# Row sums on VectorE, late transposes, and half of the first factor block summed by accumulating DMAs

### Which function is being tuned?

```python
# x, ctx: (4, 1024, 1024); factors: (8, 1024, 1024); mask, bias: rows
def quant(x):                       # fp8 e4m3, one scale for the whole tensor
    scale = 448.0 / jnp.maximum(jnp.max(jnp.abs(x)), 1e-12)
    return jnp.clip(x * scale, -448, 448).astype(float8_e4m3fn).astype(float32) / scale

x = x + einsum('bmk,bkn->bmn', quant(layernorm(x)), quant(ctx)) + mask
x = x + einsum('btd,rde->bte', layernorm(x), factors) / sqrt(8) + bias
```

### What does the change do?

Twelve of the 32 row sums go to VectorE as plain reductions, and the scale of the deviations is adapted to sums instead of means. The normalised x tiles are kept untransposed; TensorE transposes them behind the maximum of x, through three PSUM buffers, and ScalarE writes the scaled copy from PSUM, so VectorE's copies go. All tiles of the quantisation take one path: the tiles of the early path lose the separate floor, and GpSimd's three subtractions move to VectorE. The stream order puts x further forward, and the ring's two aliased slots lie in another buffer. Of the first factor block, the second four tiles are summed by accumulating DMAs in front of those of the second block, the first four by TensorE (three) and VectorE (one). GpSimd issues the DMAs ahead of the bias additions. The scalars of the second layer norm are computed for groups of tiles. All order lists are new.

```diff
-NF = KT
+NF = KT // 2
+Q = 2
-STREAM = list('xxx' + 'cxx' * 6 + 'cx' + 'c' * 9)
+STREAM = list('xcxxx' + 'cxxx' * 4 + 'c' * 11)
+SUM_VECTOR = [2 * u + 1 for u in range(X_UNITS) if u % 4 != 3]
+LN_GROUPS = [[0], [1, 2], [3, 4], [5, 6], [7]]
-PIECES = [[(0, 3), (3, 3), (6, 2)], [(0, 2), (2, 4), (6, 2)]]
+PIECES = [[(0, 3), (3, 1), (4, 4)], [(0, 2), (2, 4), (6, 2)]]
 VECTOR_ORDER = """
...
+    round.c7 less.c6 less.c7 round.x3 add.0 less.x3 add.1 inverse.0 add.2 fours.3 round.x4 twos.3
+    less.x4 round.x5 inverse.1 low.0 add.3 less.x5 add.4 round.x6 low.1 less.x6 ftop.0 add.5 fscale.0
+    inverse.2 low.2 round.x7 less.x7 flow.00 flow.01 flow.02 low.3 add.6 add.7 low.4 inverse.3
...
 POOL_ORDER = """
-    bias.0 rank.1 rank.2 bias.1 rank.3 rank.4 bias.2 rank.5 bias.3 rank.6 bias.4 bias.5 rank.7 bias.6
-    bias.7
+    rank.01 rank.02 rank.03 rank.04 rank.05 rank.06 rank.07 rank.11 rank.12 bias.0 rank.13 bias.1
+    rank.14 rank.15 rank.16 bias.2 bias.3 bias.4 rank.17 bias.5 bias.6 bias.7
...
+        fsum0 = stage[:, 2, 0:KT // 2 * BW].rearrange("p (k n) -> p k n", n=BW)
+        fsum1 = stage[:, 3, :].rearrange("p (k n) -> p k n", n=BW)
+        turn_ps = [ps_t, ps_att[0], ps_att[1]]
...
+            sp.wait_ge(sum_act, len(SUM_SCALAR))
             for f in range(NF):
+                if f >= 2:
+                    wait_used(len(REST) - ST + f - 2)
                 sp.dma_start(f_slot(f)[0], fac[f]).then_inc(f_arrival(f)[0], 16)
+            for cb in range(CB):
+                wait_used(len(REST) - ST + 2 + cb)
+                for h in range(HALVES):
+                    sp.dma_start(half(cb, h), (fac_early, fac_ranks)[cb][0, h]).then_inc(fs_first[cb][h], 16)
...
+            def add_rank(cb, r):
                 for h in range(HALVES):
                     if r == 1:
+                        po.wait_ge(fs_first[cb][h], 16)
                     else:
+                        po.wait_ge(fs_in[cb][h], 16 * (r - 1))
+                    po.dma_start(half(cb, h), (fac_early, fac_ranks)[cb][r, h], accum_op=ALU.add) \
+                        .then_inc(fs_in[cb][h], 16)
...
+            def row_sum(c):
+                src, arrival = x_tile(c)
+                dve.wait_ge(*arrival)
+                dve.tensor_reduce(xsum[:, c:c + 1], src, AX_X, ALU.add).then_inc(sum_dve, 1)
...
-            def take_xn(t):
-                dve.wait_ge(xnt_done, t + 1)
-                dve.tensor_copy(xnT[:, t, :], ps_t[:, :]).then_inc(xnt_taken, 1)
...
+            def scale_x(t):
+                if t == 0:
+                    act.wait_ge(sx_ready, 1)
+                act.wait_ge(xnt_done, t + 1)
+                act.activation(xnT[:, t, :], turn_ps[t % 3][:, :], ACT.Copy, scale=col(SX)).then_inc(xy_done, 1)
...
+            def transpose_x(t):
                 pe.wait_ge(xn_done, t + 1)
+                if t == 1:
+                    pe.wait_ge(max_done, NT)
+                if t >= 3:
+                    pe.wait_ge(xy_done, t - 2)
+                transpose(turn_ps[t % 3], xnT[:, t, :]).then_inc(xnt_done, 1)
```

More of the change, by code:

```diff
@@ L52 @@
 REST = [(w, u) for w, u in ORDER if u >= OWN_U]
[L54 to L61, removed]
-PIECES = [[(0, 3), (3, 3), (6, 2)], [(0, 2), (2, 4), (6, 2)]]
+SUM_VECTOR = [2 * u + 1 for u in range(X_UNITS) if u % 4 != 3]
+SUM_SCALAR = [c for c in range(NT) if c not in SUM_VECTOR]
+LN_GROUPS = [[0], [1, 2], [3, 4], [5, 6], [7]]
+QSEQ = ([('x', t) for t in range(3)] + [('c', k) for k in range(KT)] + [('x', t) for t in range(3, TB)])
+PIECES = [[(0, 3), (3, 1), (4, 4)], [(0, 2), (2, 4), (6, 2)]]
 NP = len(PIECES[0])
@@ L69 @@
 SCALAR_ORDER = """
[L70 to L74, removed]
@@ L76 @@
+    offset.c3 yc.4 yx.7 offset.c4 yc.5 yc.6 yc.7 offset.c5 offset.c6 offset.c7 offset.x3 offset.x4
+    offset.x5 square.0 square.1 norm.0 square.2 high.0 bound.00 norm.1 offset.x6 norm.2 high.1
+    bound.01 bound.02 offset.x7 square.3 square.4 high.2 fhigh.00 fhigh.01 norm.3 fhigh.02 norm.4
+    high.3 square.5 high.4 square.6 norm.5 square.7 norm.6 high.5 norm.7 high.6 bound.10 bound.11
+    bound.12 high.7 fhigh.10 fhigh.11 fhigh.12
 """
 VECTOR_ORDER = """
-    floor.c0 round.c0 round.c1 less.c0 round.c2 round.c3 round.c4 fours.3 less.c1 less.c2 round.c5
@@ L79 @@
[L79 to L83, removed]
@@ new lines @@
+    cabs.12 cabs.13 top.31 xtop.0 cabs.14 cabs.15 xmax.0 xscale.0 cabs.16 cabs.17 cabs.18 cabs.19
+    cabs.20 cabs.21 cabs.22 cabs.23 round.x0 cabs.24 cabs.25 cabs.26 cabs.27 cabs.28 cabs.29 cabs.30
+    cabs.31 ctop.0 round.x1 cscale.0 less.x0 round.x2 less.x1 alpha.0 round.c0 less.x2 round.c1
+    round.c2 less.c0 less.c1 round.c3 less.c2 round.c4 less.c3 round.c5 less.c4 less.c5 round.c6
+    round.c7 less.c6 less.c7 round.x3 add.0 less.x3 add.1 inverse.0 add.2 fours.3 round.x4 twos.3
+    less.x4 round.x5 inverse.1 low.0 add.3 less.x5 add.4 round.x6 low.1 less.x6 ftop.0 add.5 fscale.0
@@ L96 @@
-    second.12 second.13 second.14 second.15 second.16 second.17
+    turnx.0 spreadx.0 turnx.1 turnx.2 turnx.3 turnx.4 turnx.5 turnx.6 spreadc.0 ranks.0 ranks.1
+    turnx.7 chunk.0 third.0 chunk.1 third.1 third.2 ranks.2 third.3 chunk.2 chunk.3 third.4 chunk.4
+    third.5 chunk.5 chunk.6 third.6 chunk.7 third.7 product.3 turn.0 product.4 turn.1 product.5 turn.2
+    spread.0 product.6 turn.3 product.7 turn.4 second.00 second.01 turn.5 second.02 second.03 turn.6
+    second.04 second.05 turn.7 spread.1 second.06 second.07 second.10 second.11 second.12 second.13
@@ L97 @@
+    second.14 second.15 second.16 second.17
 """
@@ L107, in run_order @@
             steps[what](QSEQ.index((operand[0], int(operand[1:]))))
-        elif what in ('bound', 'fhigh', 'flow', 'second', 'result'):
+        elif what in ('bound', 'fhigh', 'flow', 'second', 'result', 'rank'):
             steps[what](*(int(d) for d in operand))
@@ L157, in build @@
         sc = sb("sc", [P, 31], F32)
-        ln = sb("ln", [P, TB, 6], F32)
+        ln = sb("ln", [P, 6, TB], F32)
         def col(i):
             return sc[:, i:i + 1]
-        (EPS, CTOP, CG, XTOP, XG, SW, SWD, SX, ACD, ALPHA, AC, Z, S0, W, TMP, TMP2, WARM, FTOP,
-         SXD) = range(19)
-        FLOOR_NEG, FLOOR_POS = 29, 30
+        (EPS, CTOP, CG, XTOP, XG, SW, SX, ACD, ALPHA, AC, Z, S0, W, TMP, TMP2, FTOP) = range(16)
         FG, FB, FP2, FS, BETA = ([19 + 5 * cb + i for cb in range(CB)] for i in range(5))
         def ln_col(t, i):
-            return ln[:, t, i:i + 1]
+            return ln[:, i, t:t + 1]
         L_SUM, L_SSQ, L_SD, L_R, L_TA, L_NMR = range(6)
@@ L181, in build @@
         x_in = [sem(f"x_in{u}") for u in range(OWN_U)]
+        x_first = [sem(f"x_first{j}") for j in range(UNIT)]
         c_in = [sem(f"c_in{u}") for u in range(OWN_U)]
@@ L184, in build @@
         hl_in = [sem(f"hl_in{s}") for s in range(2)]
-        fo_in = [sem(f"fo_in{s}") for s in range(OWN_U)]
-        sum_done, dev_done, max_done, cabs_done = (sem(n) for n in ("sum_done", "dev_done", "max_done", "cabs_done"))
+        sum_act, sum_dve, dev_done, max_done, cabs_done = (
+            sem(n) for n in ("sum_act", "sum_dve", "dev_done", "max_done", "cabs_done"))
         dve_step = sem("dve_step")
@@ L191, in build @@
         z_ready, sw_ready, sx_ready = sem("z_ready"), sem("sw_ready"), sem("sx_ready")
[L192 to L196, removed]
+        xn_done, xnt_done, masked = (sem(n) for n in ("xn_done", "xnt_done", "masked"))
+        xy_done, cy_done, d_done, rounded, q_dve = (
+            sem(n) for n in ("xy_done", "cy_done", "d_done", "rounded", "q_dve"))
+        fs_first = [[sem(f"fs_first{cb}{h}") for h in range(HALVES)] for cb in range(CB)]
+        fs_in = [[sem(f"fs_in{cb}{h}") for h in range(HALVES)] for cb in range(CB)]
         ones_ready = sem("ones_ready")
-        third_done, floor_ready = sem("third_done"), sem("floor_ready")
-        above_floor, floored_act = sem("above_floor"), sem("floored_act")
+        third_done = sem("third_done")
         att_done, x1_done, sq_done, sd1_done, scale_done = (
@@ L230, in c_tile @@
             return tile('c', c)
-        f_slots = [(f[:, :, :, :].rearrange("p c k n -> p (c k n)").bitcast(F32), hl_in[i], 0)
+        f_slots = [(f[:, :, :, :].rearrange("p c k n -> p (c k n)").bitcast(F32), (hl_in[i], 16))
                    for i, f in enumerate((f_hi, f_lo))]
-        f_slots += [(stage[:, i, :], st_in[i], len(REST) // RING) for i in range(ST)]
-        f_slots += [(ctxo[:, i, :], fo_in[i], 0) for i in range(OWN_U)]
-        F_AGAIN = len(f_slots) - 2
+        f_slots += [(stage[:, i, :], (st_in[i], 16 * (len(REST) // RING + 1))) for i in range(2)]
         def f_slot(f):
-            return f_slots[f if f < len(f_slots) else f - F_AGAIN]
+            return f_slots[f]
         def f_arrival(f):
-            _, arrived, before = f_slot(f)
-            return arrived, 16 * (before + (1 if f < len(f_slots) else 2))
+            return f_slots[f][1]
         def f_sums(cb, p):
@@ L252, in f_sums, with half @@
             if cb == 1:
```

(153 more changed lines are left out.)

150 lines of the change are left out of this document (49 added, 101 removed).

### What does the profiler show before the change?

The page is one execution under the profiler, slowest core; times in us unless marked ns, Lnnn a source line. Parts: engine busy times, 40 slices in busy tenths (PEclk is TensorE's granted clock), DMA queues, the critical chain, the costliest instruction groups (busy, mean ns, idle before and its releaser), DMA issues.

```text
span 246.0 us, 2168 instructions; the slowest of 8 cores (239.0 to 246.0 us)
## 1 busy us (share of the span) xinstructions
PE 118.7 (48%) x696; PEld 84.0 (34%) x696; DVE 183.8 (75%) x253; ACT 139.4 (57%) x219; POOL 58.5 (24%) x49
## 2 busy tenths in 40 slices
PE   0000113543320001002613998399648999859995
PEld 0000102422310000002400366335323889747884
DVE  0167568999899699999999999999999753370211
ACT  2699909899999921400897704795376780530000
POOL 1000493768600000030610000324344634000000
PEclk9999999999999999999975699779995999997999
DMA  6999999999988999999993800078899998110111
GB/s 184 272 326 316 271 348 345 322 345 349 342 282 288 318 338 346 325 342 337 366 341 99 318 3 0 0 136 151 151 173 172 162 173 168 44 44 21 45 62 45
DMA packets 10665, 53.33 MB, mean 217 GB/s; under 512 B 1184, under 2 KB 3232, under 8 KB 5536
## 3 DMA queue, kind: packets, MB, share of 16 engines
q1 hardware_dynamic: 8640, 45.88, 56.2%
q0 software_dynamic: 2016, 7.34, 17.3%
HBM read 51.12 MB, written 2.10 MB: 216 GB/s over the span
## 4 chain that ended last, share of the span: by engine, by line
DVE 41%; DMA 25%; PE 19%; issue 6%; ACT 4%; SPq 2%; ACTq 0%; DVEq 0%
PE ps_f L791 16%; DMA xqT<-x_rest 12%; DVE cmx L508 8%; DMA stage<-x_rest 8%; DMA stage<-c_rest 5%; DVE xo L628 3%; DVE ctxo L549 3%; DVE wq L284 3%; DVE xqT L284 3%; PE ps_att L726 3%; DVE xnT L549 2%; DVE dscr L541 2%; DVE xnT L552 2%; ACT f_hi L399 1%; DVE ln L639 1%
## 5 line engine op out<-in xcount | busy, mean ns | idle before, releaser
L702 PE MATMUL ps_t<-ident,nbuf 128*128 128x128 f32 x128 | 24.9, 359 | 59.5 <-POOL nbuf L355 29.6
L791 PE MATMUL ps_f<-f_hi,xnT 128*128 128x256 f16 x256 | 44.7, 279 | 3.5 <-DVE f_lo L681 2.6
L702 PEld LDWEIGHTS ps_t<-ident,nbuf 128*128 128x128 f32 x128 | 20.3, 187 | 63.9 <-issue 57.6
L726 PE MATMUL ps_att<-wq,xqT 128*128 128x512 bf16 x112 | 33.6, 462 | 14.7 <-DVE wq L285 7.3
L513 DVE TENSOR_REDUCE sqm<-ps_att 128x1 f32<-128x1024 f32 x22 | 26.2, 1216 | 15.5 <-ACT ps_att L407 15.5
L791 PE MATMUL ps_f<-f_lo,xnT 128*128 128x256 f16 x128 | 35.7, 279 | 0.0
L791 PEld LDWEIGHTS ps_f<-f_hi,xnT 128*128 128x128 f16 x256 | 25.6, 100 | 7.4 <-issue 4.0
L689 DVE SCALAR_TENSOR_TENSOR xo<-ps_f,sc,xo 128x256 f32<-128x256 f32 x16 | 7.7, 483 | 23.7 <-PE ps_f L791 23.7
L726 PEld LDWEIGHTS ps_att<-wq,xqT 128*128 128x128 bf16 x112 | 12.2, 114 | 34.1 <-issue 17.7
L713 PE MATMUL ps_t<-diag,ones 128*128 128x128 f32 x4 | 1.6, 495 | 45.2 <-DVE diag L566 24.1
L508 DVE TENSOR_REDUCE cmx<-stage 128x1 f32<-128x1024 f32 x16 | 18.5, 1211 | 2.2 <-DMA stage<-c_rest 2.1
(11 more groups left out here) (129 smaller groups left out, 284.6 us busy)
## 6 DMA issues: line engine op xcount, KB each, us to landing
stage<-x_rest SPq DMA_DIRECT2D x8, 1024.0 KB, 25.5
stage<-c_rest SPq DMA_DIRECT2D x8, 1024.0 KB, 13.2
fsum<-fac_ranks POOLq DMA_DIRECT2D x14, 512.0 KB, 6.2
xo<-x_own SPq DMA_DIRECT2D x4, 1024.0 KB, 11.6
ctxo<-c_own SPq DMA_DIRECT2D x4, 1024.0 KB, 29.8
xqT<-x_rest SPq DMA_DIRECT2D x4, 1024.0 KB, 24.8
xqT<-c_rest SPq DMA_DIRECT2D x4, 1024.0 KB, 14.0
stage<-fac SPq DMA_DIRECT2D x4, 1024.0 KB, 16.5
```

The lines of the kernel that those rows point to most:

```text
L702: last = pe.transpose(dst[:, k * P:(k + 1) * P], src[:, k * P:(k + 1) * P], ident[:, :])
L726: return pe.matmul(product(t)[0][:, h * H:(h + 1) * H], xqT[:, t, k * P:(k + 1) * P], wq[:, k, h * H:(h + 1) * H], start=(k == 0), stop=(k ...
L791: last = pe.matmul(dst, nT[:, t, s, k * P:(k + 1) * P], ff[:, cb, k, :], start=(k == 0 and i == 0), stop=(k == KT - 1 and i == len(parts) ...
```

### How fast was the old version?

| | us |
|---|---|
| median of two runs (lowest to highest) | 247.71 (246.72 to 248.69) |
| profiled execution, its own time | 248.11 |
| its span, slowest core (fastest) | 246.0 (239.0) |
| VectorE busy | 183.8 |
| ScalarE busy | 139.4 |
| TensorE matmul busy | 118.7 |
| GpSimd busy | 58.5 |

### What was expected?

VectorE was taken to bound the kernel's middle and TensorE its end. An earlier last product (11.5 us) and a vanished wait (5.4 us) moved the end from 246.0 to about 229 us of span, 230 us of time, range 222 to 239.

### Did it help?

Faster: a run takes 1.6% less time than it did.

The changed kernel takes 243.32 us (median of 11 runs) against 247.22 us for the kernel before (10 runs): ratio 0.984, 95% interval 0.981 to 0.988. It is 1.6% faster; 230 us, 222 to 239, had been forecast. The profiled execution took 243.43 us, its span is 241.6 us against 246.0 us.

The account below looks back on a forecast made before the run.

Parts of the forecast that it names:

- the time of the second block's DMAs: Second factor block's accumulating DMAs: start near 145 us, seven rounds of 6.2 us (43.4 us), end near 189 us.
- 6 us of slack: Before the second block: DMAs end near 189 us, 8 us of bounds, scales and splits fit before 203 us.
- The stage ahead of the context's maximum: Before 114.7 us: VectorE gains row sums of 14.6 us, loses PSUM copies of about 9.7 us, starts sooner; 2 us shorter.
- From there to the last product: Between 114.7 and 185.3 us: VectorE's work net 12.6 us less; last attention product ends near 180 us instead of 191.5 us.
- the 3 us taken off for TensorE: Up to the last product: TensorE, often at a reduced clock, will not follow VectorE's saving fully; 11.5 us counted.
- moving the subtractions to VectorE: Between 114.7 and 185.3 us: three subtractions come over from GpSimd and add 3.4 us to VectorE.
- The wait between the blocks: Between first block's matmuls (ended 215.1 us) and second block (220.5 us): 5.4 us of wait vanishes.
- The way to no gain that the prediction named: Context's maximum 10 us late, first block's DMAs hold factor scale beyond 175 us; time stays 247 us; within 2%: 0.06.

### Why was the prediction right on computing and wrong on the time?

**The main cause.** The change gains 15.7 us in the computing part, up to the end of the last attention product (175.9 instead of 191.5 us), and a chain of dependent accumulating DMAs gives most of it back. It sums half of the first factor block in seven rounds ahead of the second block's seven, on one queue, from 123.7 to 206.5 us; TensorE stands idle for 13.0 us ahead of the second block, and its next 240 matmuls take 28.5 us, at a granted clock of 0.59 in the first 6 us. With the first block's seven rounds left out, the same kernel took 228.56 us, 7.5% less than the kernel before, instead of 243.32 us: the idle time was gone and the same 240 matmuls took 26.4 us at a granted clock of 1.00. With one DMA of 256 KB per round instead of two the seven rounds still took 31 us instead of 33 us, so it is the rounds and not their bytes that cost here.

**The step that failed** is the time of the second block's DMAs: they were to start near 145 us and end near 189 us, seven times 6.2 us. They started at 156.4 us and ended at 206.5 us. For the start the prediction gave no sum. From the first issue at 123.7 us, seven rounds of the first block end at 145 us if each costs 3.0 us, about half of 6.2 us for half the bytes. They cost 4.7 us; with one 256 KB DMA per round instead of two it was still 4.4 us. The length was mis-sized because 6.2 us is the median of one DMA from issue to landing. A round is two DMAs that GpSimd issues one after the other, each waiting for its own forerunner, and it took 7.2 us. The kernel before showed this: its first round was issued at 159.0 us and ScalarE began on the sums at 208.9 us, which is 7.1 us per round (timeline of ScalarE):
```profile
208.94 0.63 ACT L464 ACTIVATE f_hi<-fsum 128x512 f16<-128x512 f32 x1 [6.35 <-DMA fsum<-fac_ranks]
```
Together the two errors are 18 us. The forecast had left 6 us of slack (189 us plus 8 us for maxima, scales and splits, against 203 us for the end of the first block), so the DMAs became the chain that sets the end.

The Trainium skill, "DMA: Bandwidth & Descriptors", section "Anatomy of one DMA — SWDGE (gpsimd) path", gives a DMA issued from GpSimd a fixed cost of about 2.0 us plus its bytes at 436 GB/s. An estimate by that page is 2.6 us for 256 KB and 3.2 us for 512 KB. These traces agree that a large part is fixed (one such DMA of 256 KB at a time kept the DMA engines busy 0.44 of the time), and disagree on the size: 4.0 us for a 256 KB accumulating DMA alone, 6.3 us at the median for 512 KB with two in flight. The measurement decides.

**The stage ahead of the context's maximum.** Forecast 2 us shorter in spite of twelve row sums on VectorE; it was 2.4 us shorter (diagonal at 112.27 instead of 114.72 us). The size was right, though the prediction gave it without a sum: VectorE was 3.6 us more busy there (91.9 instead of 88.3 us) and 6 us less idle.

**From there to the last product.** The forecast took 12.6 us off VectorE's work and added that TensorE would not follow fully, so the product was to end near 180 us instead of 191.5 us; it ended at 175.9 us. VectorE's part came out: from the diagonal to the start of the product it was 58.3 us instead of 70.6 us, 12.4 us less. The miss is the 3 us taken off for TensorE: of 2 us ahead of the maximum and 12.6 us behind it, 11.5 us were counted. TensorE did follow, as in both kernels it waited for VectorE's last step (2.4 us before, 1.4 us after), and the product itself took 5.33 us instead of 6.20 us.

That VectorE's 12.6 us came so close is luck in part, as its waits were left out of the sum. In the kernel before, two steps on VectorE took 2.23 and 2.35 us while GpSimd ran its subtractions of 2.35 us; the same operations take 0.69 us and some 0.16 us otherwise. So moving the subtractions to VectorE cost 3.4 us and gave back 3.7 us. Against that, one rounding step in the changed kernel took 2.98 us beside a bias addition on GpSimd, 1.8 us more than the others, and VectorE's idle time in this stretch rose from 1.2 to 3.1 us.

**The wait between the blocks.** The prediction counted 5.4 us of wait in the kernel before, from the end of one piece of the chain at 215.1 us to 220.5 us, and let it vanish as the DMAs came earlier. A last group of the first block, 2.8 us of matmuls that could not vanish, ran in that gap. The idle time was 2.6 us, and the DMAs were not its cause: with the accumulating DMAs issued 28 to 37 us earlier in the kernel before the time stayed (ratio 0.997, 0.993 to 1.002), and with the spreading matmul one group earlier besides (ratio 0.998, 0.994 to 1.002) the 2.6 us stayed too. In VectorE's list the last two low parts of the second block's factors stand behind the result of that last group, and this order explains the 2.6 us; it was not changed in a run of its own. In the changed kernel this gap is gone, as forecast, but for another reason.

**The way to no gain that the prediction named** had the context's maximum 10 us late and the first block's sums so late that they hold their scale beyond 175 us. In the changed kernel the maximum is 2.4 us early, the sums land at 158.6 us and ScalarE waits 2.2 us for them. Sums that late came only when rounds of the second block were put between them: sums at 175.8 us, VectorE 15.4 us idle, and no clear gain over the change (0.979, 0.973 to 0.986, against 0.984, 0.981 to 0.988).

**What the added rounds were paid with.** The saved additions on VectorE were paid with rounds of DMA. In the kernel before, GpSimd's queue stood free until 159.0 us, and its sums were needed late: VectorE had their maximum at 211.54 us (its timeline, below) and TensorE took it up at 215.1 us, so there was slack of some 3 us.
```profile
211.54 0.29 DVE L664 TENSOR_SCALAR diag<-ident,sc 128x128 f32<-128x128 f32 x1
```
The seven added rounds took the 33 us from 123.7 to 156.4 us, so the second block's rounds start only 2.6 us and end only 2.4 us earlier than in the kernel before, while the computing that needs them comes 15.7 us earlier.

### What carries over to other kernels?

Work moved off the busiest engine needs a price on the path that receives it, and for accumulating DMAs into one place that price is the number of dependent rounds times the time of a round. That time did not follow the bytes: 4.4, 4.7 and 7.2 us for rounds of 256 KB, 512 KB and 1 MB. Small rounds left the DMA engines idle for much of the time (busy 0.44 at 256 KB), those of 1 MB did not (0.95). Take a round from the issues in the trace (from the first issue to the last landing, divided by the rounds), not from the median landing time of one DMA. Before a gap between two pieces of a chain is called a wait, look at the timeline of the engine in it.

### What did the runs show of the hardware?

**Accumulating DMAs moved half as much at the same busy share.** At a DMA share near 1 plain loads moved 342 GB/s and accumulating ones 175 GB/s. The plain ones went over SyncE's queue and the accumulating ones over GpSimd's, and no run has plain loads on GpSimd's queue, so it is not shown which of the two halves the rate. In the run with rounds of the second block issued between those of the first, two rounds of 256 KB DMAs and one of 512 KB DMAs together took 14.1 us instead of 16.6 us in turn.

**A tiny VectorE step can last as long as GpSimd's additions.** In the run with the spreading matmul one group earlier, GpSimd added three biases in a row, and VectorE's step on a single column took as long. GpSimd's and VectorE's timelines (start, duration, us):
```profile
177.14 4.02 POOL L380 TENSOR_TENSOR xo<-xo,biasb 128x512 f32<-128x512 f32 x3
```
```profile
176.74 4.45 DVE L640 SCALAR_TENSOR_TENSOR ln<-ln 128x1 f32<-128x1 f32 x1
```
The same in the kernel before, with two of GpSimd's subtractions; the first of them meets VectorE's step on a whole tile:
```profile
117.01 2.35 POOL L285 TENSOR_TENSOR xqT<-dscr,xnT 128x1024 bf16<-128x1024 f32 x1 [9.13 <-DVE xnT L552]
...
121.31 2.35 POOL L285 TENSOR_TENSOR xqT<-dscr,xnT 128x1024 bf16<-128x1024 f32 x1 [1.95 <-DVE xnT L552]
```
```profile
117.68 2.23 DVE L541 TENSOR_SCALAR dscr<-dscr 128x1024 f32<-128x1024 f32 x1
...
121.33 2.35 DVE L621 SCALAR_TENSOR_TENSOR sc<-sc 128x1 f32<-128x1 f32 x1
```
Where GpSimd is idle, the column step of 4.45 us takes 0.16 us (at 181.86 us), so nearly all of the 4.45 us is a wait. The Trainium skill, "SBUF — State Buffer", section "SBUF: two separate sides", says that VectorE and GpSimd share one pair of ports as an exclusive lock, also for a VectorE step with two SBUF inputs against a GpSimd step that reads SBUF. These rows agree with it for the two steps on one column, which both have two such inputs and end within 0.03 us of GpSimd's; which engine took hold first they do not show, as the record of the 4.45 us step begins 0.40 us ahead of GpSimd's. Three biases in a row on GpSimd held this step for the whole 4.0 us; spread out, as in the kernel before, the longest such step beside a bias took 1.57 us.
